# Another order of gathers, residual additions and scatters on GpSimd, in a routed expert kernel

**Profiler page.** The page is one execution under the profiler, slowest core; times in us unless marked ns, Lnnn a source line. Parts: engine busy times, 40 slices in busy tenths (PEclk is TensorE's granted clock), DMA queues, the critical chain, the costliest instruction groups (busy, mean ns, idle before and its releaser), DMA issues.

```text
span 91.0 us, 1828 instructions
## 1 busy us (share of the span) xinstructions
PE 78.6 (86%) x637; PEld 73.1 (80%) x637; DVE 72.8 (80%) x159; ACT 60.7 (67%) x119; POOL 58.0 (64%) x64
## 2 busy tenths in 40 slices
PE   0298969999999999999999999999999999999000
PEld 0044249999999999999999999999999999898000
DVE  2585056999999999999999999999999999996300
ACT  4548222885978778796969696969695949495000
POOL 6376787881300027978888888888888888470800
PEclk9999999999999999999999999999999999999965
DMA  0999969999989799999999999996411111101110
GB/s 18 386 410 425 374 162 342 378 403 430 499 353 510 306 329 407 407 434 407 423 409 425 405 430 398 432 403 258 128 51 58 55 65 51 52 0 51 58 54 0
DMA packets 4776, 25.46 MB, mean 280 GB/s; under 512 B 1012, under 2 KB 1014, under 8 KB 2656
## 3 DMA queue, kind: packets, MB, share of 16 engines
q1 hardware_dynamic: 2576, 18.88, 50.9%
q0 software_dynamic: 2048, 6.20, 18.7%
q10 hardware_dynamic: 144, 0.26, 0.8%
HBM read 23.34 MB, written 4.19 MB: 303 GB/s over the span
## 4 chain that ended last, share of the span: by engine, by line
PE 63%; DVE 16%; DMA 7%; ACT 5%; issue 3%; POOL 1%; DVEq 0%
PE ps_h L551 26%; PE ps_y L590 19%; PE ps_r L577 8%; DVE w_lo L431 6%; PE ps_tr L530 5%; DMA pair<-pairs,gather_idx 4%; ACT w_hi L281 3%; DMA tok<-ids 3%; DVE xkT L410 2%; PE ps_r L568 2%; DVE ps_tr L404 2%; DVE gated L439 2%; DVE in_slot L389 1%; DVE ps_tr L410 1%; POOL out L238 1%
## 5 line engine op out<-in xcount | busy, mean ns | idle before, releaser
L551 PE MATMUL ps_h<-xkT,wt 128*128 128x128 f32 x256 | 31.6, 276 | 0.4 <-DVE xkT L461 0.2
L551 PEld LDWEIGHTS ps_h<-xkT,wt 128*128 128x128 f32 x256 | 30.2, 192 | 1.2 <-issue 1.1
L223 POOL DMA_INDIRECT pair<-pairs,gather_idx x16 | 25.1, 1570 | 6.9 <-issue 4.3
L431 DVE TENSOR_TENSOR w_lo<-wt,w_hi 128x1024 fp32r<-128x1024 f32 x16 | 21.1, 1320 | 2.0
L238 POOL DMA_INDIRECT out<-orow,scatter_idx x16 | 18.1, 1134 | 6.8 <-POOL orow L230 3.9
L230 POOL TENSOR_TENSOR orow<-pair,gated 128x256 f32<-128x256 f32 x14 | 10.4, 740 | 11.5 <-DMA out<-x 10.0
L281 ACT ACTIVATE w_hi<-wt 128x1024 fp32r<-128x1024 f32 x16 | 16.8, 1049 | 0.4 <-DMA wt<-weights 0.4
L301 ACT ACTIVATE xrT_hi<-ps_tr 128x256 fp32r<-128x256 f32 x14 | 5.4, 383 | 11.4 <-DVE ps_tr L410 11.4
L590 PE MATMUL ps_y<-w_hi,hT_hi 128*128 128x256 f32 x64 | 11.5, 303 | 0.0
L426 DVE TENSOR_TENSOR hT_lo<-ps_h,hT_hi 128x512 fp32r<-128x512 f32 x16 | 11.0, 686 | 0.5 <-ACT hT_hi L295 0.5
L285 ACT ACTIVATE relu<-ps_h 128x512 f32<-128x512 f32 x16 | 9.6, 599 | 2.0 <-PE ps_h L551 1.0
(11 more groups left out here) (75 smaller groups left out, 95.5 us busy)
## 6 DMA issues: line engine op xcount, KB each, us to landing
wt<-weights SPq DMA_DIRECT2D x16, 1024.0 KB, 19.3
out<-x SPq DMA_DIRECT2D x4, 512.0 KB, 14.0
cst<-consts ACTq DMA_DIRECT2D x1, 258.0 KB, 2.8
pair<-pairs,gather_idx POOLq DMA_INDIRECT x16, 8.0
out<-orow,scatter_idx POOLq DMA_INDIRECT x16, 3.1
tok<-ids SPq DMA_DIRECT2D x1, 8.0 KB, 2.5
```

The costliest lines, as they stand in the source:

```text
L223: pool.indirect_dma_start(pair[e % PS][:, :], None, pairs, bass.IndirectOffsetOnAxis(ap=gather_idx[:, e:e + 1].bitcast(U32), axis=0), boun ...
L431: nc.vector.tensor_tensor(w2_lo[e % 2][:, :], wt[e % WS][:, W2:2 * W2], w2_hi[e % 2][:, :].bitcast(F32), ALU.subtract).then_inc(w2_lo_done, 1)
L551: ins = nc.tensor.matmul(ps_h[e % 2][:, f * C:(f + 1) * C], w1[:, k, f * P:(f + 1) * P], xkT[e % 2][:, k * C:(k + 1) * C], start=(k == f = ...
```

**Old kernel.**

- time, median of 3: 92.79 us (92.22 to 93.72)
- the profiled execution: time, span: 92.73 us, 91.0 us
- PE busy: 78.6 us, 86%
- VectorE (DVE) busy: 72.8 us, 80%
- ScalarE (ACT) busy: 60.7 us, 67%
- GpSimd (POOL) busy: 58.0 us, 64%
- chain that ended last: PE 63%, DVE 16%, DMA 7%, ACT 5%
- GpSimd, longest wait: 10.0 us, addition at L230, for the DMA out<-x

**Computes.**

```python
xprev = concat([shift_state[:, None], x[:, :-1]], axis=1)
xk = x + (xprev - x) * time_maa_k
xr = x + (xprev - x) * time_maa_r
e_idx = token_ids * 5099 % 16
slot = where(pos < 128, e_idx * 128 + pos, 2048)      # pos: place within the expert
h = square(relu(expert_in @ w_key))                   # [16,128,256] @ [16,256,512]
y = (h @ w_value)[slot]                               # [16,128,512] @ [16,512,256]
out = x + sigmoid(xr @ w_recept.T) * y
```

**Modification.** GpSimd adds the residual first in its turn and gathers after it, with a wait for the addition that last read the pair buffer. The wait for the copy of x to out moves from turn 0 to turn 3, and the scatters of experts 0 to 7 are issued in turns 3 to 7: one, one, two, two, two. From expert 8 on each is scattered in its own turn.

```diff
-            pool.wait_ge(scatter_idx_done, 1)
+            scatters = {3: (0,), 4: (1,), 5: (2, 3), 6: (4, 5), 7: (6, 7)}
             for e in range(E):
                 if e + 2 < E:
                     pool.wait_ge(gated_done, e + 1)
+                    add_residual(e)
                 if e + AHEAD < E:
+                    if e + AHEAD >= PS:
+                        pool.wait_ge(added, e + AHEAD - PS + 1)
                     gather(e + AHEAD)
-                if e == 0:
+                if e == 3:
+                    pool.wait_ge(scatter_idx_done, 1)
                     pool.wait_ge(out_filled, 16 * B)
-                if e + 2 < E:
-                    add_residual(e)
-                scatter(e)
+                for s in scatters.get(e, (e,) if e > 7 else ()):
+                    scatter(s)
```

**Effect.** Change in run time: +4.5%.

The changed kernel takes 97.23 us (median of 4, 95.84 to 97.32) against 92.50 before (median of 4, 92.05 to 93.72). The ratio is 1.0447, with a 95% interval of 1.0366 to 1.0528: slower by 4.5%. The profiled execution took 97.24 us, with a span of 95.5.

A forecast was written before the change was run, and what follows sets the result against it. The prediction took PE to set the pace through the experts, at 4.37 us a turn. From 92.8 us it took off 0.45 for additions clear of w_lo and added 0.15, giving 92.5 us, range 91.9 to 93.3.

The forecast's parts named there:

- What bounds the kernel before: Through the experts PE sets the pace, 4.37 us a turn; VectorE's w_lo, stretched by GpSimd's additions, loses about 0.45 us.
- 0.45: us PE loses before its last ps_h group, claimed to come back as late additions keep clear of VectorE's w_lo.
- What a turn with two scatters costs: GpSimd's turns 5 to 7: 4.7 to 5.7 us against 4.37, additions slip 1 to 3 us, 0 to 0.3 us lost.
- The order inside a turn: On GpSimd, additions come right behind their gated product, so late ones keep clear of w_lo and 0.45 us comes back.
- the meeting with w_lo: GpSimd's additions overlapping VectorE's w_lo: one or two expected from turns 5 to 7, at up to 0.5 us each.
- The way to be slower that I named: After the bunched turns four additions in a row meet w_lo: 1.4 us on PE, time 93.8 us.
- The tail stays as it is: The stretch behind PE's last matmul was claimed to stay unchanged.

**Why the prediction was wrong.**

I forecast 92.5 us (91.9 to 93.3) and gave slower by over 2% a chance of 0.03; it took 97.2. The main cause: the deferred scatters bring the reuse of a row buffer from four turns down to one, while a scatter needs 7.3 to 7.7 us to land because weights stream, and GpSimd's additions then wait 15.6 us for scatters. The gather, which the change puts between an addition and its scatter, makes each such loop longer; with the gather left where it was, the late scatters alone took 93.58 us. With eight row buffers in place of four, and the schedule of the change untouched, those waits are gone: the profiled execution takes 92.26 us where the changed kernel takes 96.92 on the same chip, both with a fast start.

- **What bounds the kernel before: PE, with VectorE close behind, and the last turns stretched where GpSimd's addition meets w_lo.** Right. With eight buffers the additions come right behind their products, w_lo takes 1.27 us in each of the last four turns where it took 1.67 to 1.75 in three of them, and PE's last group starts at 78.15 in place of 78.49. The 0.34 us was to be 0.45 (two earlier w_lo were stretched there, to 1.55 and 1.72 us, by late additions, as I had allowed for), and it does not show clear of noise in times: with the order of addition and gather changed alone, the ratio is 0.9974 (0.9921 to 1.0027). The Trainium skill, GPSIMD Engine Reference, Key points, says that GpSimd shares its SBUF interfaces with VectorE and contends with VectorE instructions that have two SBUF inputs. The trace of the kernel before agrees: w_lo has two such inputs and goes from 1.23 to 1.7 us under an addition; hT_lo, with one input in PSUM, takes 0.69 us with an addition over most of it.
- **What a turn with two scatters costs: 4.7 to 5.7 us, from the engine's own instructions, so additions slip by 1 to 3 us.** This is the step that failed. I added up the time in which GpSimd issues (1.0 us a scatter) and put the wait for the landing at nothing. The sum itself was about right: with eight buffers, where no addition waits for a scatter, those turns took 4.5, 5.6 and 6.3 us. The change leaves the wait on scattered in front of the addition as it is, but moves the scatter it waits for. Before, an addition waited for a scatter issued four turns, 16.5 us, earlier; now expert 0's scatter goes out in turn 3 and expert 4's addition wants its buffer in turn 4. The wait turned real: the addition of expert 5 started at 56.83 us, though its product was ready at 45.0, so it slipped by 12 us. The trace of before held the price: scatters issued between 36 and 57 us landed in 6.1 to 7.1 us there, while the page's median over all of them was 3.1. The Trainium skill, Perfetto Trace Analysis, DMA Instruction — SWDGE (GPSIMD), says that the profile ends such an instruction when its descriptors are made, not when the data has moved. The traces agree: the scatter shown as 1.03 us at 38.51 released its buffer 7.7 us later.
- **Why the landing is slow.** With the later weights cut to an eighth, DMA moved 98 GB/s between 46 and 56 us in place of 418, the scatters from 45 us on landed in 2.4 to 3.7 us, the three waits fell from 15.6 to 7.5 us (4.8 of them for a scatter issued while weights still streamed), and the profiled execution took 92.32 us. The streaming weights make the landing long.
- **The order inside a turn: I saw gather and addition change places and priced only the meeting with w_lo.** Late scatters alone, with the gather ahead of the addition, took 93.58 us, and the new order alone took 92.31; together they took 97.2. The two losses do not add up to the whole; each part makes the other dear. In the changed kernel one loop is addition 1.5, gather 1.3 with its gap, 0.3 of other gaps, landing 7.3: 10.5 us, from the addition of expert 4 to that of 5. With the gather behind the scatters this loop and the next are 6.9 and 8.0 us, scatters land in 5.9 to 6.5, and the time is 94.09 us, beside 93.77 for the kernel before in the same session (ratio 1.012, 0.998 to 1.026). The gather between addition and scatter so costs its own 1.3 us and 1.0 us or more of landing in each of two loops. The longer landing is not bound to late scatters: with every scatter in its own turn and right behind a gather it took 6.8 to 7.9 us, and 6.1 to 7.1 in the kernel before, whose gather is issued 3 us ahead of the scatter. That the gather slows the landing by lying ahead in the same queue is an inference; only the landings are measured.
- **Why 12 us of slip become 4.5 and not 12, and why the other kernels hardly pay.** Once gathers end, GpSimd's turn is 2.0 or 2.7 us against PE's 4.4, so it catches up. In all the traces where GpSimd is late at the end, the last scatter starts 25.1 to 26.3 us behind the addition of expert 6 (61.09 to 86.16; 64.19 to 89.66; 63.71 to 89.96). In no trace do PE and VectorE allow the last scatter before 84.9. So, as an estimate from these starts, an addition of expert 6 up to about 60 us is free, and each us behind that costs about one or a little more. Late scatters alone came to 61.1 and paid about 1 us; the changed kernel came to 64. There the lateness reached VectorE as well: in one of its two traces VectorE waited 1.3 us for an addition to free a buffer of gated.
- **The way to be slower that I named: four additions in a row meet w_lo, 93.8 us.** Not what happened: with GpSimd held up, only two of the last w_lo were stretched (1.71 us each).
- **The tail stays as it is.** Wrong: GpSimd issues the last three scatters one after the other, 1.3 us apart, and the last starts 3.4 us after VectorE has its row ready; before that was 0.3.

One difference between the two profiled executions is no effect of the change, and explains little of the time: PE's first eight ps_h matmuls took 1.85 us in that of the changed kernel and 1.13 in that of before. Both values were seen in kernels with and without the late scatters, and a second trace of the changed kernel with 1.13 took 96.92 us, only 0.3 less: the 1.4 us that it was ahead at the first scatter were lost again in the landings, 7.5, 7.6 and 6.1 us against 7.7, 7.3 and 4.5. What its rarer executions at 95.8 us do otherwise stays open.

**What to carry to other kernels.**

When an asynchronous store is put off, look for who waits on its buffer: the slack is the number of buffers less the turns by which it was put off, and it must be longer than the landing time of that stretch, not the median of the run or the issue time on the engine. Here it was one turn, 4.4 us, against landings of 7.3 us and more. Between making a row and storing it, put nothing that can as well be done while the store lands. And an engine that is off the critical path has a budget of lateness: work out from its fastest turns by when it must be back, since behind that point every microsecond cost about one here.

**What the runs showed that I had not expected.**

- A scatter of 128 KB issued between 36 and 57 us, at some 416 GB/s of traffic, takes 6.8 to 8.0 us to land right behind a gather (6.7 and 7.9 as the second scatter behind one) and 5.9 to 7.1 with no gather just ahead of it; it takes 2.4 us at the least once the weights are in.
- PE's first eight matmuls of ps_h run in 1.85 us or in 1.13 from one execution to the next, while the profile shows a granted clock of 1.00, the 2.4 GHz level, in both. Why is open.
- The last gathers may be issued up to 9 us later than before at no wait of PE: the last one went out at 70.98 us in the changed kernel and at 62.13 before, and PE shows no wait for a pair buffer behind the first.
